# TensorE's column chunks in a loop of four chunks, with four value buffers and all key copies on ScalarE

## The diff under test

TensorE's column chunks 16 to 47 of each image are no longer written out, but run in a loop on TensorE alone: one turn does four chunks, there are eight turns for each image, and the loop's first instruction is placed at the start of a block of instructions. The counts that the waits in the loop compare with are computed from the loop's register. So that four chunks use the same buffers in each turn, there are four value buffers instead of three; the fourth lies in `shared`, where strips of x lie in the first stage. GpSimd now copies q and ScalarE copies k for each column chunk; before, ScalarE took q of every sixth chunk in the first column pass, and GpSimd took k of every other chunk in the second.

```diff
-    VBUF = 3
+    VBUF = 4
...
-    COPIES = {i: (ON_ACT if i % 6 == 5 else ON_POOL, ON_ACT) if i < 2 * CHUNKS else
-              (ON_POOL, ON_ACT if i % 2 else ON_POOL) for i in range(FIRST_COL, LAST_PASS)}
+    COPIES = {i: (ON_POOL, ON_ACT) for i in range(FIRST_COL, LAST_PASS)}
...
-        v_chunk = sb("v_chunk", [H, VBUF, LINES, P])
+        v_own = sb("v_own", [H, VBUF - 1, LINES, P])
+        v_chunk = [v_own[:, u] for u in range(VBUF - 1)] \
+            + [shared[:H, TC:TC + LINES * P].rearrange("p (l c) -> p l c", l=LINES)]
...
+        def v_buffer(i):
+            return i % VBUF if RING_FIRST <= i < RING_END else i % 2
...
-                if i >= VBUF:
-                    sp.wait_ge(pv_done, chunk_no(b, i - VBUF) + 1)
-                sp.dma_start(v_chunk[:, i % VBUF], src).then_inc(v_in[i % VBUF], 16)
+                u = v_buffer(i)
+                if v_user(i) is not None:
+                    sp.wait_ge(pv_done, chunk_no(b, v_user(i)) + 1)
+                elif u == VBUF - 1:
+                    sp.wait_ge(t_done, t_no(b, 0, STRIPS))
+                sp.dma_start(v_chunk[u], src).then_inc(v_in[u], 16)
...
+            def column_scores(b, four, j):
+                n = chunk_no(b, 4 * four + j)
+                pe.wait_ge(probs_done, 2 * n - 1)
+                for engine in (ON_POOL, ON_ACT):
+                    pe.wait_ge(copied[engine], b * (LAST_PASS - FIRST_COL) + 4 * four + (j + 1 - FIRST_COL))
+                q, k = by_line(cols[:, j % 2, 0]), by_line(cols[:, j % 2, 1])
+                for l in range(LINES):
+                    for e in range(HG):
+                        rows = slice(e * HD, (e + 1) * HD)
+                        last = pe.matmul(bank[bank_of(FIRST_COL + j, e)][:H, l * W:(l + 1) * W],
+                                         k[rows, l], q[rows, l], start=True, stop=True, skip_group_check=True)
+                last.then_inc(scores_done, 1)
+
+            def column_values(b, four, j):
+                n = chunk_no(b, 4 * four + j)
+                pe.wait_ge(v_in[j], v_loads(b, FIRST_COL + j) + (four - FIRST_COL // VBUF) * 16)
+                pe.wait_ge(o_taken, n)
+                pe.wait_ge(probs_done, 2 * n + 2)
+                for l in range(LINES):
+                    for e in range(HG):
+                        last = pe.matmul(o_one[e * HD:(e + 1) * HD, l * W:(l + 1) * W],
+                                         v_chunk[j][:, l, e * HD:(e + 1) * HD],
+                                         probs[:, j % 2, e, l * W:(l + 1) * W], start=True, stop=True,
+                                         skip_group_check=True)
                 last.then_inc(pv_done, 1)
...
-                for i in BETWEEN:
+                for i in range(RING_FIRST, FIRST_COL):
                     scores(b, i)
                     if i > RING_FIRST:
                         values(b, i - 1)
+                with nc.Fori(FIRST_COL // VBUF, LAST_PASS // VBUF, engines=bass.OrderedEngineSet([mybir.EngineType.PE]),
+                             head_slot={mybir.EngineType.PE: 0}) as four:
+                    for j in range(VBUF):
+                        column_scores(b, four, j)
+                        if j:
+                            column_values(b, four, j - 1)
+                        else:
+                            column_values(b, four - 1, VBUF - 1)
+                for i in BEFORE_C:
+                    scores(b, i)
+                    values(b, i - 1)
...
+                    if s == 1:
+                        act.wait_ge(pv_done, chunk_no(b, RING_END))
```

More of the change, by code:

```diff
@@ L240, in combo, with v_loads, v_user @@
             return COMBOS[i // CHUNKS]
+        def v_buffer(i):
+            return i % VBUF if RING_FIRST <= i < RING_END else i % 2
+        def v_loads(b, i):
+            mine = [e for e in range(CHUNKS_IMG) if v_buffer(e) == v_buffer(i)]
+            return (b * len(mine) + mine.index(i) + 1) * 16
+        def v_user(i):
+            return max((e for e in range(i) if v_buffer(e) == v_buffer(i)), default=None)
         def in_ring(i):
@@ L550, in scores @@
                     pe.wait_ge(probs_done, b * 2 * CHUNKS_IMG + user + 1)
-                if RING_FIRST <= i <= FIRST_COL:
+                if RING_FIRST <= i < FIRST_COL:
                     pe.wait_ge(qk_taken, taken_no(b, STRIPS, 0))
@@ L569, in values @@
             def values(b, i):
-                pe.wait_ge(v_in[i % VBUF], nth(b, i, VBUF, CHUNKS_IMG))
+                pe.wait_ge(v_in[v_buffer(i)], v_loads(b, i))
                 if i:
@@ L577, in values @@
                         last = pe.matmul(o_one[e * HD:(e + 1) * HD, l * W:(l + 1) * W],
-                                         v_chunk[:, i % VBUF, l, e * HD:(e + 1) * HD],
+                                         v_chunk[v_buffer(i)][:, l, e * HD:(e + 1) * HD],
                                          probs[:, i % 2, e, l * W:(l + 1) * W], start=True, stop=True,
+                                         skip_group_check=True)
+                last.then_inc(pv_done, 1)
+            def column_scores(b, four, j):
[20 more added lines that the diff above has]
+                                         probs[:, j % 2, e, l * W:(l + 1) * W], start=True, stop=True,
                                          skip_group_check=True)
```

## The program it belongs to

```python
def retention(q, k, v, decay_h, decay_w, num_heads):
    ...
    qk_h = jnp.einsum('bnhwc,bnHwc->bnhHw', q, k)
    qk_h = qk_h * decay_h[None, :, :, :, None]
    out_h = jnp.einsum('bnhHw,bnHwc->bnhwc', qk_h, v)
    qk_w = jnp.einsum('bnhwc,bnhWc->bnhwW', q, k)
    qk_w = qk_w * decay_w[None, :, None, :, :]
    out_w = jnp.einsum('bnhwW,bnhWc->bnhwc', qk_w, v)
    out = (out_h + out_w) * 0.5
    return out.transpose(0, 2, 3, 1, 4).reshape(B, H, W, C)
residual = x
h = layer_norm(x, ln1_g, ln1_b)
q, k, v = jnp.split(h @ qkv_w + qkv_b, 3, axis=-1)
h = retention(q, k, v, decay_h, decay_w, HEADS)
x = residual + (h @ proj_w + proj_b) * gamma
h = layer_norm(x, ln2_g, ln2_b)
return x + jax.nn.gelu(h @ ffn_w1 + ffn_b1, approximate=False) @ ffn_w2 + ffn_b2
```

## The kernel as it stood

| what | before |
|---|---|
| TensorE matmuls busy | 3643.7 us (94%), 61812 |
| TensorE weight loads busy | 3433.9 us (88%), 61812 |
| VectorE busy | 2580.3 us (66%), 7799 |
| ScalarE busy | 2103.7 us (54%), 4130 |
| GpSimd busy | 1809.8 us (47%), 1558 |
| instructions of all engines | 143628 |
| instruction queue q14 | 140 packets, 1.15 MB |
| HBM | 82 GB/s over the span |

### Its profile

How to read it: one execution, slowest core, us unless ns; L and a number is a source line. 1 busy time by engine, 2 the same in 40 slices (tenths; PEclk the granted TensorE clock), 3 DMA queues, 4 the chain that set the end, 5 groups by cost and what they waited for, 6 DMA issues and landing times.

```text
span 3891.5 us, 143628 instructions
## 1 busy us (share of the span) xinstructions
PE 3643.7 (94%) x61812; PEld 3433.9 (88%) x61812; DVE 2580.3 (66%) x7799; ACT 2103.7 (54%) x4130; POOL 1809.8 (47%) x1558
## 2 busy tenths in 40 slices
PE   7989999899997999989999899998999989999899
PEld 6979989799896998879988799987999879998799
DVE  5667656676667765677656766667666676666765
ACT  3545655456554565545655456554565545655455
POOL 0057810578106770157701677016770267702677
PEclk9989999799999999979999899988999889998899
DMA  3332223322233223332233322332223322233221
GB/s 101 100 95 71 77 81 97 92 72 74 83 97 100 68 74 91 94 90 68 74 90 97 87 73 72 99 90 85 77 74 97 89 86 74 72 98 92 82 76 55
DMA packets 409079, 326.90 MB, mean 84 GB/s; under 512 B 27776, under 2 KB 387456, under 8 KB 408448
## 3 DMA queue, kind: packets, MB, share of 16 engines
q1 hardware_dynamic: 408448, 317.71, 27.9%
HBM read 212.75 MB, written 104.86 MB: 82 GB/s over the span
## 4 chain that ended last, share of the span: by engine, by line
PE 84%; DVE 8%; issue 3%; ACT 3%; POOL 1%; DMA 1%; SPq 0%; ACTq 0%; DVEq 0%
PE ps L541 42%; PE ps L644 15%; PE ps L565 11%; PE ps L577 11%; DVE probs L906 4%; PE ps L533 4%; ACT img L794 1%; DMA v_chunk<-v_rows 1%; POOL act_t L492 1%; DVE h_t L895 1%; ACT act_t L798 1%; ACT shared L716 0%; DVE bn L829 0%; ACT img L747 0%; ACT h_t L712 0%
## 5 line engine op out<-in xcount | busy, mean ns | idle before, releaser
L906 DVE TENSOR_TENSOR probs<-ps,decay 80x800 f32<-80x800 f32 (+2 forms) x1024 | 958.8, 977 | 262.4 <-PE ps L565 262.1
L459 POOL COPY cols<-img 128x400 f32<-128x400 f32 x296 | 259.4, 891 | 1483.0 <-PE ps L541 1259.4
L492 POOL TENSOR_TENSOR act_t<-img,act_t 128x512 fp32r<-128x512 f32 x400 | 517.7, 1294 | 399.9 <-ACT act_t L798 381.1
L794 ACT ACTIVATE img<-ps,up_bias 128x256 f32<-128x256 f32 x800 | 332.2, 466 | 650.2 <-PE ps L541 650.1
L541 PE MATMUL ps<-h_t,w_qkv 128*128 128x256 f32 x4800 | 654.1, 289 | 10.2 <-DVE shared L915 7.7
L644 PE MATMUL ps<-w_down,act_t 128*128 128x256 f32 x4800 | 624.1, 286 | 27.2 <-POOL act_t L492 21.0
L644 PEld LDWEIGHTS ps<-w_down,act_t 128*128 128x128 f32 x4800 | 586.0, 191 | 40.7 <-ACT img L794 24.5
L577 PE MATMUL ps<-probs,v_chunk 80*32 80x80 f32 x20480 | 541.8, 256 | 83.7 <-DVE probs L906 34.7
L541 PEld LDWEIGHTS ps<-h_t,w_qkv 128*128 128x128 f32 x4800 | 598.1, 192 | 24.7 <-issue 15.2
L541 PE MATMUL ps<-h_t,w_up 128*128 128x256 f32 x4800 | 614.1, 284 | 1.9 <-DVE h_t L895 1.7
L541 PEld LDWEIGHTS ps<-h_t,w_up 128*128 128x128 f32 x4800 | 594.2, 193 | 4.6 <-DVE h_t L895 4.6
(11 more groups left out here) (69 smaller groups left out, 4611.3 us busy)
## 6 DMA issues: line engine op xcount, KB each, us to landing
v_chunk<-v_rows SPq DMA_DIRECT2D x512, 200.0 KB, 2.8
img<-in_x SPq DMA_DIRECT2D x232, 256.0 KB, 2.8
v_rows<-shared SPq DMA_DIRECT2D x400, 128.0 KB, 2.1
out<-img SPq DMA_DIRECT2D x200, 256.0 KB, 2.2
shared<-in_x SPq DMA_DIRECT2D x168, 256.0 KB, 3.0
img<-in_L_conv_ffn_w SPq DMA_DIRECT2D x2, 512.0 KB, 7.9
img<-in_L_conv_qkv_w SPq DMA_DIRECT2D x1, 768.0 KB, 6.2
img<-in_L_conv_proj_w SPq DMA_DIRECT2D x1, 256.0 KB, 6.7
```

The lines of the kernel that those rows point to most:

```text
L459: pool.tensor_copy(by_line(cols[:, i % 2, j]), lines((q_img, k_img)[j], i)).then_inc(copied[ON_POOL], 1)
L492: pool.tensor_tensor(act_t[:, 1, ks], act_f[:, ks], act_t[:, 0, ks].bitcast(F32), ALU.subtract).then_inc(act_lo[half], 1)
L794: last = act.activation(act_f[:, k], rot[half][:, i * STRIP:(i + 1) * STRIP], ACT.Gelu, bias=up_bias[:, k:k + 1])
L906: dve.tensor_tensor(probs[:, i % 2, heads].rearrange("p e (l n) -> p e l n", l=LINES), ps[:H, first:last + 1, 0:CH].rearrange("p e (l n) - ...
```

## A guess before measuring

Instruction fetch was taken to bound the column chunks; then 1.99 us a chunk and GpSimd's 2.18. Saving 12.4 us an image, less 1.9 and 2, left 8.5, 68 in all: 3822 us, range 3765 to 3990.

## Measured

Change in run time: -3.3%.

The changed kernel took 3770.28 us (median of 4 runs, 3765.91 to 3773.86), the kernel before 3897.5 us beside it: a ratio of 0.9671, 95% interval 0.9639 to 0.9703, so about 127 us less. It is faster, as forecast, by nearly twice the 68 us that the prediction counted; 3770 lies near the lower end of its range. The profiled execution has a span of 3764.1 us.

The account below looks back on a forecast made before the run.

Parts of the forecast that it names:

- the 68 us that the prediction counted: Net saving forecast in the column chunks: 8.5 us an image, 68 us in all, from instructions no longer fetched.
- The reading of the waits as instruction fetch: TensorE's unexplained column-chunk waits are instruction fetches, a packet every 1.6 chunks, about 0.48 us a chunk, 123 us in all.
- The doubt whether three blocks stay: Whether a loop turn's three packets stay in TensorE's instruction memory: 128 KiB, or only two 16 KiB lines; slower 0.29.
- the rival that the prediction priced at 3.95 us for one jump: Packets do not stay; 56 jumps back wait 3.95 us each, two packets a turn still stall: 4095 us; slower 0.29.
- the size of the loss per image: In each image's 32 column chunks, 79.1 us, fetching costs about 0.48 us a chunk, 15 us an image.
- Two smaller terms: Column loop: GpSimd needs 2.18 us a chunk in the first pass; first-turn stalls 1.9 us, branches and waits 2 us an image.
- The pace without stalls: Column chunks that meet no stall take 1.99 us each, read from two chunks of the profile.

## Looking back

### Why the direction was right and the gain nearly twice as large

The main cause of the 127 us is that TensorE's instructions for the column chunks stay in its memory from the first turn of the loop on. The kernel before fetched 491 packets of 256 instructions, the changed one 352, and its column stages take 547 instead of 664 us. With the chunks written out again and everything else as changed, the kernel took 3893 us and fetched 491 packets: nothing was left of the gain.

**The reading of the waits as instruction fetch was right.** The prediction took the waits that tear groups of matmuls apart, such as one of 0.81 us, for fetching, since nothing in the profile ended them, and expected one for every 256 instructions. They went with the packets: from 63.5 us over the whole span to 10.1, of which 2.3 stand in the loop.

**The doubt whether three blocks stay was settled in favour of the loop.** Six blocks stay too: with eight chunks in a turn the kernel took 3797 us with 376 packets. Eleven do not: with sixteen chunks it took 3974 us with 512 packets, and each jump back waited 3.6 to 4.9 us. That is the rival that the prediction priced at 3.95 us for one jump; its price for a jump was about right (4.3 us on average), its condition was not met. The Trainium skill, "Runtime: NRT & Kernel Launch", section "Instruction fetch mechanics", gives TensorE 128 KiB or 2048 instructions: the runs agree, as a body of eight chunks (1,280 matmuls and weight loads) stayed and one of sixteen (2,560) did not. The same section speaks of only two lines of 16 KiB; for TensorE these runs contradict that. That crossing a block boundary is "mostly hidden", as it also says, does not hold for these small matmuls: a chunk of 160 instructions without a wait for instructions takes 1.99 us, so a block's 256 are used up in 3.2 us, while the written-out code got through one in about 3.8 us (1.6 chunks at 2.40 us).

**The step that failed is the size of the loss per image.** The prediction took one image, the third, with a stage of 79.1 us and put all of the loss above 1.99 us a chunk down to waits for instructions. That image had a granted clock of 0.98; the eight stages average 83.05 us at clocks down to 0.73. For the third image itself the sum came out close, 70.6 us counted after the change and 69.85 measured, in part by luck: 15 to 16 us of that stage ran at 1.2 GHz, which the sum did not know, and against it stand costs that were taken too dear. Over the eight images 59 us more were gained than the 68 counted: 32 because the stages before average 83.05 us and not 79.1, 17 because those after average 68.4 and not 70.6, and 10 outside the stages. The term that was missing is the lower clock behind the waits. Time at 1.2 GHz is twice the missing share of the granted clock times the stage's length: 233.7 us of the eight stages before, 88.2 after. A chunk at that level takes 3.06 us, so 76.4 chunks before and 28.8 after. The chunks left ran in 2.40 us each before and 2.02 after.

| part of the gain in the column stages | worked out as | us |
|---|---|---|
| chunks that run at 2.4 GHz in both | 179.6 x (2.40 - 2.02) | 68 |
| chunks no longer run at 1.2 GHz | (76.4 - 28.8) x (3.06 - 2.02) | 49 |
| sum; measured 664.4 - 547.4 | | 117 |

The second part is the one that the prediction did not see; that the first is as large as its 68 us is chance. How the 117 us divide depends on the order of counting: with the chunks of before at their 2.40 us, the clock's part is 47.6 x (3.06 - 2.40) = 31 us and the other 86. So the lower clock cost some 31 to 49 us, and since the clocks are given to two digits, each bound can be some 4 us off. That the waits bring the clock down, and not the stage as such, is borne out by runs: the clock fell ten times in the middle of the stages before and twelve times with the chunks written out again, but not once in the changed kernel, and once in the same loop begun elsewhere in a block, in a first turn and 2.2 us behind a wait for issue of 1.05 us; in the loop of sixteen chunks it fell during four of the eight long waits at the jump back. Waits for instructions are not the only ones: at the entry of the third stage of the changed kernel the clock fell behind 2.50 us of waiting for a DMA.

**Two smaller terms were taken too dear.** GpSimd was to need 2.18 us a chunk in the first column pass, the sum of a copy's and an addition's durations. In the trace after the change such durations overlap a little at their ends: from copy to copy it took 2.05 us, and TensorE ran ten chunks of that pass at 1.97 us. A first turn with stalls and the jumps were to cost 3.9 us an image. But in four of the eight images the whole first turn runs at 1.2 GHz, where four chunks take 12 us, and TensorE waits for issue there once, 0.35 us; and a jump back costs about 0.2 us, an estimate: before the scores, gaps of that size, put down to a copy, stand at the heads of turns, every fourth chunk here and every eighth in the loop of eight. In the other direction, the second column pass took 2.04 us a chunk against 1.99 counted. There TensorE waits for ScalarE at eight of the sixteen chunks, 0.3 us each: ScalarE now copies every k, and takes each product out of PSUM behind such a copy.

**The pace without stalls was right, but it is not TensorE's own.** The prediction called two chunks of the third image, at 1.99 us each, free of stalls. They are free of waits for instructions, but one holds a wait for VectorE; the other took 1.80 us. The line of before:

```profile
1169.96 0.90 PE L577 MATMUL ps<-probs,v_chunk 80*32 80x80 f32 x40 [0.39 <-DVE probs L906]
```

In the loop VectorE's eight multiplications for four chunks take 7.50 of the 7.83 us of a turn in the first column pass of the third image, so there VectorE sets the pace of 1.97 us a chunk. The lines of after:

```profile
1148.52 7.50 DVE L968 TENSOR_TENSOR probs<-ps,decay 80x400 f32<-80x400 f32 x8 [0.23 <-PE ps L612]
1156.35 7.50 DVE L968 TENSOR_TENSOR probs<-ps,decay 80x400 f32<-80x400 f32 x8 [0.32 <-PE ps L612]
```

**The placing at a block's start brings nothing here.** With the loop begun at place 232 of a block the kernel took 3769.9 us, against 3770.3 at place 0, with the same 352 packets.

What stays open: about 10 us of the difference between the two profiled executions lies outside the column stages. With the chunks written out again that part was 3225.7 us, as good as before, so the loop brings these 10 us too. Time at 1.2 GHz outside the stages, worked out in the same way, went from about 109 to 70 us; that this is the whole of it was not shown.

### What to carry to other kernels

Where a stretch of many small matmuls shows short waits on nothing that the profile names, at even distances in instructions, count the packets of the instruction queue: the stretch may be running as fast as its code arrives, and a loop whose body stays in TensorE's memory removes that. Choose the body well inside what stays (here 1,280 matmuls and weight loads did and 2,560 did not), and no longer than it must be, since the first turn is still fetched (3797 us with eight chunks in a turn, 3770 with four). Before one stage is taken for eight, look at the granted clock of all of them: short waits can cost twice, once by themselves and once by the low clock behind them.

### What the runs showed of the hardware that was not expected

Two microseconds of waiting cost more than two. Behind a wait of 2.01 us the clock stayed at 1.2 GHz for about 20 us, with 3.06 us a chunk instead of 2.40: some 4 us more, by estimate (20 / 3.06 x 0.66). On the other hand waits for instructions are hardly seen while the clock is low: of the 81 in the eight column stages of before, one, of 0.60 us, lies wholly in a spell at 1.2 GHz, though such spells take a third of the time. A block then lasts 4.9 us (256 instructions at 160 in 3.06 us), against the 3.8 us in which the written-out code got through one at 2.4 GHz. So the two losses take turns. And the loop that is too long, with sixteen chunks in a turn, loses more than its jumps back wait: they wait 34.6 us in sum, but the kernel is 81 us slower than with the chunks written out, with 366 instead of 229 us of its stages at 1.2 GHz.
